# Two groups of the radial network at a time at the ends of rounds 0 to 6, and a sum on TensorE in round 3

**Profile.** How to read it: one execution, slowest core, us unless ns; L and a number is a source line. 1 busy time by engine, 2 the same in 40 slices (tenths; PEclk the granted TensorE clock), 3 DMA queues, 4 the chain that set the end, 5 groups by cost and what they waited for, 6 DMA issues and landing times.

```text
span 4117.6 us, 80158 instructions
## 1 busy us (share of the span) xinstructions
PE 2988.7 (73%) x16150; PEld 2262.4 (55%) x16150; DVE 3178.9 (77%) x10386; ACT 2326.6 (57%) x5908; POOL 2203.9 (54%) x2216
## 2 busy tenths in 40 slices
PE   5988878878878883222588878887999655466665
PEld 5986666656656662221466656664455455455443
DVE  7888888879989996877788878886333488776666
ACT  0007777767767774444689979887444466521111
POOL 1007777745545554555345445553444455477776
PEclk8559999999999995555799999998555555587776
DMA  3326676686666677888555645554444588733332
GB/s 94 93 67 164 188 193 189 191 163 149 147 126 152 147 149 134 162 161 157 137 154 158 164 133 163 159 153 123 128 119 119 143 211 212 182 105 98 98 98 78
DMA packets 793885, 592.85 MB, mean 144 GB/s; under 512 B 87884, under 2 KB 708509, under 8 KB 793804
## 3 DMA queue, kind: packets, MB, share of 16 engines
q1 hardware_dynamic: 723404, 449.52, 39.5%
q0 software_dynamic: 70400, 142.50, 19.0%
HBM read 342.79 MB, written 250.71 MB: 144 GB/s over the span
## 4 chain that ended last, share of the span: by engine, by line
DVE 28%; issue 17%; PE 17%; POOL 15%; ACT 13%; DMA 5%; SPq 2%; DVEq 1%; ACTq 1%; POOLq 0%
POOL g_src L561 8%; POOL g_dst L561 4%; DVE run L1457 4%; ACT x_out L944 3%; ACT e_out L944 3%; DVE z_st L1406 3%; POOL out_dram L615 3%; DMA work<-in_edge_weight_dram 3%; PE ps_e L648 3%; PE ps_h L822 2%; SPq L286 2%; DVE u_st L1406 2%; DVE v_sb L1501 2%; DVE v_sb L1498 2%; PE ps_h L671 2%
## 5 line engine op out<-in xcount | busy, mean ns | idle before, releaser
L561 POOL DMA_INDIRECT g_src<-table,index_slot_or_local x1000 | 978.2, 978 | 907.3 <-PE ps_e L637 499.9
L561 POOL DMA_INDIRECT g_src<-table,index_slot_or_zero x600 | 607.3, 1012 | 535.8 <-PE ps_e L637 313.2
L642 PE MATMUL ps_r<-ident,run 128*125 128x128 f32 x600 | 127.2, 345 | 451.5 <-DVE run L1457 449.0
L1457 DVE TENSOR_TENSOR_SCAN run<-mask,run,ps_e 128x500 f32<-128x500 f32 (+1 forms) x275 | 344.0, 1251 | 139.8 <-PE ps_e L637 114.3
L944 ACT ACTIVATE x_out<-v_sb,u_nb,u_rs 125x128 f32<-125x128 f32 x1000 | 411.5, 494 | 0.0
L561 POOL DMA_INDIRECT g_src<-in_x_dram,index_src x200 | 211.3, 1056 | 334.9 <-PE ps_xT L637 257.2
L642 PEld LDWEIGHTS ps_r<-ident,run 128*125 128x125 f32 x600 | 97.4, 231 | 514.6 <-DVE run L1457 403.7
L637 PE MATMUL ps_e<-ident,g_src 125*128 125x125 f32 x1300 | 237.2, 314 | 138.3 <-DMA g_src<-table,index_slot_or_local 109.4
L637 PEld LDWEIGHTS ps_e<-ident,g_src 125*128 125x128 f32 x1300 | 178.9, 164 | 251.6 <-issue 189.3
L770 PE MATMUL ps_h<-x2T,w_gcn 128*128 128x500 f32 x500 | 263.7, 610 | 51.9 <-ACT x2T L944 37.5
L648 PEld LDWEIGHTS ps_h<-w_gcn,h2T 128*125 128x125 f32 x2000 | 255.0, 192 | 65.8 <-issue 62.8
(11 more groups left out here) (251 smaller groups left out, 8051.1 us busy)
## 6 DMA issues: line engine op xcount, KB each, us to landing
table<-e_out SPq DMA_DIRECT2D x400, 224.0 KB
g_dst<-table SPq DMA_DIRECT2D x300, 224.0 KB
x_in<-in_x_dram SPq DMA_DIRECT2D x200, 224.0 KB
out_dram<-x_out SPq DMA_DIRECT2D x200, 224.0 KB
table<-loc SPq DMA_DIRECT2D x150, 224.0 KB
loc<-table SPq DMA_DIRECT2D x150, 224.0 KB
g_src<-table,index_slot_or_local POOLq DMA_INDIRECT x1000
work<-in_dst_ext_dram SPq DMA_DIRECT2D x50, 250.5 KB
```

Source lines behind the costliest of these rows:

```text
L561: pool.indirect_dma_start(out=dst[:, j, :], out_offset=None, in_=src, in_offset=bass.IndirectOffsetOnAxis(ap=index[:, j:j + 1], axis=0)).t ...
L642: i = nc.tensor.transpose(rows(bank)[:, j, :], src[:, j * P:(j + 1) * P], ident[:, :])
L1457: v.tensor_tensor_scan(run[b][:, :], mask[:, bass.ds(g * C, C)], xT[b][:, :] if r == 0 else ps[e_bank(r, b)][:, 0:C], run[1 - b][:, C - 1: ...
```

**Timings so far.**

- time, median of 3 runs: 4120.7 us (4118.86 to 4121.67)
- the profiled execution's own time, its span: 4119.41 us, 4117.6 us
- busy: TensorE matmul / VectorE / ScalarE / GpSimd: 73% / 77% / 57% / 54%
- mean granted TensorE clock: 0.792 of full speed
- HBM read / written: 342.79 MB / 250.71 MB
- chain that ended last, by engine: DVE 28%, issue 17%, PE 17%, POOL 15%, ACT 13%, DMA 5%
- in that chain: the loads of `edge_weight`: 3%

**Task.**

```python
# layer 1
x = user_emb; acc = x
for _ in range(3):
    x = segment_sum(x[src] * norm[:, None], dst, n)
    acc = acc + x
return acc / 4
# layer 3
x = clip(r, 0, 1)
emb = exp(-0.5 * ((x[:, None] - centers) * 7) ** 2) * 8 ** 0.5 * (r <= 1)   # [E, 8]
h = silu(emb @ mlp_w0 + mlp_b0)                                             # [E, 64]
h = silu(h @ mlp_w1 + mlp_b1)                                               # [E, 64]
w = (h @ mlp_w2 + mlp_b2).reshape(-1, 4, 32)                                # [E, 128]
... # w weights the messages of layer 3
```

**Patch.** The embedding of all edges is computed in the setup, in a tile of 80 rows (10 blocks of 2,500 edges, 8 rows each). The three layers run after the last step of rounds 0 to 6, for four double groups after rounds 0 to 3 and three after rounds 4 to 6: two groups stand side by side in the 128 rows, by weights that are laid out in blocks. Their loads and stores of intermediate results are gone; the final weights are stored as before, at the start of the next round. In round 3, TensorE sums two of the three self rows in PSUM, VectorE needs one operation less for the sum, and ScalarE does the last scaling, one step later. The mask of the scans becomes one byte per element.

```diff
-        mask = sb("mask", [128, E], BF16)
+        mask = sb("mask", [128, E], U8)
...
+        AFTER = {**{r: range(4 * r, 4 * r + 4) for r in range(4)},
+                 **{r: range(3 * r + 4, 3 * r + 7) for r in range(4, 7)}}
+        assert AFTER[6].stop == PAIRS
+        SPAN = WIDE // C
+        weight_bank = ("h3", "x2T")
+
+        def double(i):
+
+            q, lo = divmod(i, SPAN)
+            return q, lo, (2 * q * SPAN + lo, (2 * q + 1) * SPAN + lo)
...
         def _(sp):
+            for q in range(BLOCKS):
+                setup(length[q * NB:(q + 1) * NB, :],
+                      a["edge_weight"][q * WIDE:(q + 1) * WIDE].unsqueeze(0).to_broadcast([NB, WIDE]))
...
+                sp.dma_start(mw0[q * NB:(q + 1) * NB, q // 2, q % 2 * HID:(q % 2 + 1) * HID], a["mlp_w0"]
+                             ).then_inc(s["setup_out"], 16)
...
                                 wait(sp, "e_var", 2 * PAIRS + g - 2, sep=True)
+                                wait(sp, "acc_ps", g - 2, sep=True)
...
-                    if r == 3:
-                        wait(sp, "rad_rdy", g - 2, sep=True)
-                        sp.dma_start(length[b], a["edge_weight"][bass.ds(g * C, C)].unsqueeze(0)
-                                     .to_broadcast([NB, C])).then_inc(got_ew[b], 16)
-                    if r == 6:
-                        wait(sp, "m1_ps", g - 2, sep=True)
-                        sp.dma_start(emb_in[b], radial[bass.ds(g, 1)].rearrange("o n c -> (o n) c")
-                                     ).then_inc(got_rad[b], 16)
-                    if r == 7:
-                        wait(sp, "m3_ps", g - 2, sep=True)
-                        sp.dma_start(hid2[b][0:HID], hidden[bass.ds(g, 1)].rearrange("o n c -> (o n) c")
-                                     ).then_inc(got_hid[b], 16)
...
+            def weight_stores(r):
+                for i in AFTER.get(r, ()):
+                    for h, g in enumerate(double(i)[2]):
+                        wait(sp, "m3_sb", 2 * i + h)
+                        transfer(sp, edge_rows(edge_w, g), w_rows[i % 2][h], put_w[i % 2][h])
...
                 loads(r, 0, Parts(r, 0))
+                weight_stores(r - 1)
...
         def _(pe):
+                        if r == 3:
+                            wait_dma(pe, got_self[b], 3 * (k + 1), LOAD)
+                            if not isinstance(k, int):
+                                wait(pe, "e_var", 2 * PAIRS + g - 2)
+                            for i in (1, 2):
+                                add = mm(ps[acc_bank[b]][0:P, 0:J * D], ident[0:P, 0:P], flat(self_in[i][b]),
+                                         start=(i == 1), stop=(i == 2))
+                            add.then_inc(s["acc_ps"], 1)
...
+            def radial(r):
+
+                if r not in AFTER:
+                    return
+                K = CHAIN_AT[r]
+                m, t = (2 * min(K - i, PAIRS + NODE_PAIRS - 1) + 1 for i in (1, 2))
+                wait(pe, "h1_sb", m)
+                wait(pe, "h2_sb", m)
+                wait(pe, "h3_sb", t)
+                wait(pe, "x2_T_sb", m)
+                if r < 2:
+                    wait(pe, "loc1_sb", min(m, 2 * PAIRS - 1))
+                    wait(pe, "loc2_sb", min(m, 2 * PAIRS - 1))
+                pe.wait_ge(s["emb_rdy"], 1)
+                if r == 3:
+                    wait(pe, "e_var", 4 * PAIRS - 1)
+                n, stop = AFTER[r].start, AFTER[r].stop
+                for i in range(n, stop + 2):
+                    if i < stop:
+                        q, lo, _ = double(i)
+                        wait(pe, "m1_sb", i - 1)
+                        mm(ps["h1"][:, 0:C], mw0[:, q, :], emb[:, lo * C:(lo + 1) * C], start=True, stop=True
+                           ).then_inc(s["m1_ps"], 1)
+                    if i - 2 >= n:
+                        wait(pe, "m3_sb", 2 * (i - 3) + 1)
+                        wait(pe, "m2_sb", i - 2)
+                        for h, bank in enumerate(weight_bank):
+                            half = slice(h * HID, (h + 1) * HID)
+                            by_rows(bank, hid2[i % 2][half], mw2[half, :], bias=2).then_inc(s["m3_ps"], 1)
+                    if n <= i - 1 < stop:
+                        wait(pe, "m2_sb", i - 2)
+                        wait(pe, "m1_sb", i - 1)
+                        mm(ps["h2"][:, 0:C], mw1[:, :], hid1[(i - 1) % 2], start=True, stop=True
+                           ).then_inc(s["m2_ps"], 1)
+
+            rounds(pe, body, radial)
...
         def _(act):
+            act.wait_ge(s["emb_lo"], 2)
+            f(emb[:, :], emb[:, :], ACT.Square, bias=centre[0:BLOCKS * NB, 0:1], scale=float(NB - 1)
+              ).then_inc(s["emb_sq"], 1)
+            act.wait_ge(s["emb_sq"], 1)
+            f(emb[:, :], emb[:, :], ACT.Exp, scale=-0.5).then_inc(s["emb_exp"], 1)
...
+            def scaled(k, b):
+
+                g = 2 * k + b
+                wait(act, "e_vv", 2 * (2 * PAIRS + g) + 1)
+                wait_dma(act, put_e[b], 3 * PAIRS + k, LOAD)
+                for j in range(J):
+                    i = f(e_out[b][:, j, :], e2[b][:, j, :], ACT.Copy, scale=e_sc[b][:, j:j + 1])
+                i.then_inc(s["e_rdy"], 1)
...
                     late(part.before(), 0)
                     late(part.before(), 1)
-                    radial_mlp(A, 1)
                     edge_1(A)
+                    if r == 3 and part.before():
+                        scaled(k - 1, 0)
                     if r == 7 and part.before():
                         normed_b(k - 1)
-                    radial_mlp(B, 1)
                     edge_1(B)
-                    w_to_sb(A)
-                    w_to_sb(B)
-                    if r == 6:
-                        edge_2(r, k, A)
-                        radial_mlp(A, 2)
-                        edge_2(r, k, B)
-                        radial_mlp(B, 2)
-                    radial_emb()
-                    if r != 6:
-                        edge_2(r, k, A)
-                        edge_2(r, k, B)
+                    if r == 3 and part.before():
+                        scaled(k - 1, 1)
+                    edge_2(r, k, A)
+                    edge_2(r, k, B)
...
+            def radial(r):
+
+                if r not in AFTER:
+                    return
+                n, stop = AFTER[r].start, AFTER[r].stop
+                for i in range(n, stop + 2):
+                    if i < stop:
+                        wait(act, "m2_ps", i - 2)
+                        wait(act, "m1_ps", i)
+                        f(hid1[i % 2], ps["h1"][:, 0:C], ACT.Silu, bias=mb[:, 0:1]).then_inc(s["m1_sb"], 1)
+                    if i - 2 >= n:
+                        for h, bank in enumerate(weight_bank):
+                            wait_dma(act, put_w[i % 2][h], (i - 2) // 2, LOAD)
+                            wait(act, "m3_ps", 2 * (i - 2) + h)
+                            f(w_rows[i % 2][h], rows(bank), ACT.Copy).then_inc(s["m3_sb"], 1)
+                    if n <= i - 1 < stop:
+                        wait(act, "m3_ps", 2 * (i - 3) + 1)
+                        wait(act, "m2_ps", i - 1)
+                        f(hid2[(i - 1) % 2], ps["h2"][:, 0:C], ACT.Silu, bias=mb[:, 1:2]
+                          ).then_inc(s["m2_sb"], 1)
...
             def finish(r):
...
+                if r == 3:
+                    scaled(PAIRS - 1, 0)
+                    scaled(PAIRS - 1, 1)
                 if r == 7:
                     normed_b(PAIRS - 1)
+                radial(r)
...
         def _(dve):
+            v.tensor_scalar(emb[:, :], length[:, :], 0.0, 1.0, ALU.max, ALU.min).then_inc(s["emb_lo"], 1)
...
+            dve.wait_ge(s["emb_exp"], 1)
+            v.scalar_tensor_tensor(out=emb[:, :], in0=length[:, :], scalar=1.0, in1=emb[:, :],
+                                   op0=ALU.is_le, op1=ALU.mult).then_inc(s["emb_rdy"], 1)
...
+                if r == 3:
+                    return
...
-                        q = Steps(dve, s["step3"], 2 * J + 3, g)
+                        q = Steps(dve, s["step3"], 2 * J + 2, g)
                         wait_dma(dve, got_self[b], 3 * (k + 1), LOAD)
-                        q.inc(v.tensor_tensor(e3[b][:, :, :], self_in[1][b][:, :, :], self_in[2][b][:, :, :], ALU.add))
+                        wait(dve, "acc_ps", g)
+                        wait(dve, "e_rdy", G - 2)
+                        q.inc(v.scalar_tensor_tensor(out=flat(e2[b]), in0=flat(self_in[0][b]), scalar=5.0,
+                                                     in1=ps[acc_bank[b]][0:P, 0:J * D], op0=ALU.mult, op1=ALU.add))
                         wait(dve, "e_ps_free", 2 * PAIRS + g)
                         q.wait()
-                        q.then(v.tensor_tensor(e1[b][:, :, :], e1[b][:, :, :], e3[b][:, :, :], ALU.add))
-
-                        wait(dve, "e_rdy", G - 2)
-                        q.then(v.scalar_tensor_tensor(out=flat(e2[b]), in0=flat(self_in[0][b]), scalar=5.0,
```

(123 more changed lines are left out.)

51 lines of the change are left out of this document (13 added, 38 removed).

**After the run.** The kernel now needs 1.8% more time.

The changed kernel takes 4191.85 us (4182.66 to 4211.09), against 4119.78 us for the kernel before: a ratio of 1.0181, 95% interval 1.0144 to 1.0218. It is slower by some 72 us. The profiled execution took 4195.77 us, its span is 4194.0 us.

The account below looks back on a forecast made before the run. Bounds: TensorE in round 6, edge-weight waits in round 3 (then a new loop), VectorE's work in round 7. Sum: 4121 - 105 - 45 + 65 + 12, about 4048 us; predicted 4045 us, 3965 to 4115.

Parts of the forecast that it names:

- Round 3: Round 3: edge-weight wait and four VectorE operations per group go, but a new loop near 17 us per step leaves 0 us.
- a new loop of near 17 us per step: Round 3: load 5.4 us, TensorE sum 4, rows and ScalarE scalings about 4, VectorE 3.3, then the next load.
- The way to the other side: Round 3 loop takes 19 us, ends hide nothing: 65 and 85 us more, about 4200 us; slower overall had 0.14.
- Round 6: Round 6, TensorE-bound: without two radial layers, steps fall from about 15.7 to 11 us; 23 steps save about 105 us.
- Round 7: Round 7: a load, a store and matmuls go; step falls from 14.2 to 12.4 us, saving 45 us.
- The ends: Ends of rounds 0 to 6: some 80 us of radial layers remain beyond TensorE's idle time, less 15 for gathers.
- the block that was reckoned at full clock: Ends of rounds: radial block on TensorE takes 22 us after rounds 0 to 2, 17 after 4 and 5.
- the other two ends: Ends of rounds 3 and 6: radial block on TensorE takes 39 us after round 3, 30 after round 6.
- Setup: Setup: longer loads and the embedding add 12 us.

**Why the prediction was wrong.**

**Main cause.** The forecast was 4045 us; the kernel takes 4191.85. What turned a gain into a loss is round 3, where two edits hurt as a pair: TensorE sums two self rows, and ScalarE does the last scaling one step later. ScalarE works in order and had the late scaling behind the row scaling. The row scaling waits for the rows, the rows stand behind the sum on TensorE, and the sum waits for the self rows that SyncE loads. So the late scaling, which needs nothing of all this, waited for the loads, and the stores, VectorE's addition and the next loads waited for it. Loading and computing then alternate instead of overlapping: a step of 19.9 us instead of 16.65, and 479 us for the steps of the round instead of 401. With only the order of the two scalings turned on ScalarE, the kernel took 4087.18 us (ratio 0.9928 to the kernel before); with the sum back on VectorE 4059.37 us; with the scaling back on VectorE 4092.74 us; with both back 4073.03 us. In the profiled executions the pair costs 5.1 us per step, the sum on TensorE alone 1.3 us of it, the late scaling alone nothing. What else holds the step at 16 us while TensorE sums stays open.

**Round 3, forecast 0 us, measured 78 us more in its steps.** This is the step that failed. The forecast took the gain from the edge weights, which are loaded there no more, to be used up by a new loop of near 17 us per step. The loop was drawn rightly: load, sum, rows, row scaling, late scaling, VectorE, load. One term was mis-sized, the load. In the trace the sum took 3.5 to 3.8 us (forecast 4), rows and ScalarE 3.2 (about 4), VectorE 3.1 (3.3), and the load, from the last result of VectorE to the next sum, 9.9 us where 5.4 were forecast. Over 23 steps the mean of that load is 10.0 us. 5.4 us was six issues and one flight. About 1.2 us of the difference is a wait that the forecast didn't have: SyncE issues the loads behind the stores, which wait for the late scaling. With the stores issued one step later, the load took 7.75 us. The rest is a longer time from issue to landing. In the loop the held stores of both groups, the eight gathers and both groups' loads all start within some 12 us; that this crowd makes it long is likely, but wasn't tried alone. With both edits undone, round 3 shows the gain from the edge weights by itself, 44 us against the kernel before; the two edits took 119 us of the kernel's time. The way to the other side that the forecast had named, a loop of 19 us with ends that hide nothing and about 4200 us, is close in its total, in part by luck: the loop did come, but the ends did hide a part, and round 7, which that way left at 45 us of gain, gave none.

**Round 6, forecast 105 us less, measured 125 us less in its steps.** Two radial layers left TensorE there, and the gathers were to set the step at 11 us. The mechanism was right. TensorE gave up 218 busy us, and GpSimd's gathers became the floor, at 10.4 us per step. The chain of waits from 3200 to 3240 us in the kernel after holds nothing else:

```profile
by line: POOL g_src L554 76.5%; issue 24.4%
```

**Round 7, forecast 45 us less, measured 3 us less in its steps.** A load, a store and matmuls per group were to go, and the step to fall from 14.2 us to 12.4, little above VectorE's busy time of 11.3. What failed is the reading of the old limit. The 14.2 us were 355 us divided by 25 steps, but that window held also the end of the round; the step was 13.36 us before and is 13.24 now. The traffic that went away was hardly the limit. It was a loop between ScalarE and VectorE, which the chain of waits shows in the kernel before, with two scalings on ScalarE and the first of three operations on VectorE:

```profile
3457.61 1.26 ACT e L944 x4
3458.87 1.18 ACT loc L944 x4
...
3460.07 0.70 DVE e L1561
```

and the same, under other line numbers, in the kernel after:

```profile
3453.97 1.17 ACT e L946 x4
3455.14 1.17 ACT loc L946 x4
...
3456.34 0.70 DVE e L1572
```

The DMA engines, 0.83 busy before, did not set that step: they went to 0.59, and it stayed.

**The ends, forecast 65 us, measured 84 us by leaving the layers out.** The radial layers now stand as blocks on TensorE between the rounds, seven of them, and part of each was to fill time in which TensorE idled before. Without the layers the changed kernel took 4108.32 us. The direction was right, the size too small. With them, the seven spans between the rounds are 114 us longer, where some 80 were forecast (the forecast's own terms, blocks of 169 us less 84 us of idle time, make 85), and some 27 of these come back as longer steps of the rounds, where 15 were forecast. The term that was too small is the block that was reckoned at full clock, after rounds 0, 1, 2, 4 and 5: 77 us instead of 40, while the other two ends made 37 instead of 45. After round 1 TensorE worked on the block for 27 us (1233.0 to 1260.3 us) instead of 22. In the trace it waits there for ScalarE's first layer (3.4 us of idle time before 1238.08), and the next three products take 1.9 to 2.0 us for two instructions each, against 1.0 us later in the same block. The span grew by 17.5 us there, not by 10.

**Setup, forecast 12 us, measured 19.** More loads stand ahead of the first scan (40.5 us before, 56.1 us now), and the last operation of the embedding, over 2,500 columns, takes 2.75 us of VectorE after the preparation.

**The sum.** Against the kernel before, the spans between the rounds grew by 119 us, the setup by 19 and the steps of round 3 by 78; the steps of round 6 gave back 125 us, those of round 7 3 us, and those of rounds 0, 1, 2, 4 and 5 12 us. With 1 us in round 8 that is some 77 us, and the two profiled spans differ by 76. The forecast's terms made 73 us less: round 3 is 78 us of the miss, the ends (119 less 12, against 65) and round 7 42 each, the setup 7, and round 6 took 20 off it.

**What the busy share didn't tell.** The Trainium skill, in Perfetto Trace Analysis, section Identifying the Most-Contended Engine, says to take the engine with the highest occupancy and optimize it first. Among the engines that compute, that was VectorE in round 3 (315 of 401 us), and the change took 108 busy us off it. These traces disagree as far as the time goes: with the order that the change brought, the round became 78 us longer, and the waits, not the occupancy, told why. The Trainium skill, in Perfetto Trace Analysis, section DMA Optimizations, has the hint that one issuing engine for loads and another for stores may help, in loops above all. No run here did that. With the stores issued one step later, on the same engine, the kernel took 4144.73 us instead of 4191.85, and the first load started 0.35 us after VectorE's last result instead of 1.6.

**What to carry to other kernels.**

When a piece of work moves to an engine that works in order, ask what stands ahead of it there and what that waits for: deferred work belongs ahead of the work that waits for new data. Two edits can cost far more together than each alone (here 5.1 us per step against 1.3 and nothing), so draw the loop with both in it, with the stores that stand ahead of the loads, and with room for transfers that take longer when they no longer overlap with the computing (here 10.0 us instead of 5.4). Divide a window by its steps only after its start and end have been cut off, and look in the chain of waits before a busy engine is called the limit.

**What the runs showed of the hardware.**

- TensorE's clock changed inside most steps of the changed round 3. In one step the same four instructions of the sum took 3.54 us for group A, which came after 12.85 us of idle time, and 1.88 us for group B, right behind it; the granted clock, in the last column but two of these windows of the same kernel, is 0.50 (1.2 GHz) at the first and 1.00 (2.4 GHz) at the second, with TensorE busy in between:

```profile
1800.00:1802.00 2.00, 1.89 (x3) 0.84 (x4) 0.00 (x0) 0.00 (x0) 0.00 (x0) 0.50 0.79 168
...
1804.00:1806.00 2.00, 2.00 (x9) 1.03 (x9) 0.00 (x0) 1.62 (x7) 0.00 (x0) 1.00 0.00 0
```

- The scan took 1.25 us with the mask in one byte per element as with the mask in two bytes.
- SyncE's four issues for two tables took 1.74 us from 1811.36 us on in the changed kernel, and 4.53 us from 1835.09 us on. In windows of 2 us the DMA share was 0.62 and 1.05 during the first, and 1.02, 1.00 and 0.94 during the second, so the share alone doesn't tell the two apart; the cause stays open.
